# One transfer of eleven tiles for the third weight matrix of an expert, in place of two

## What was changed

`W3_LOADS` becomes one entry of eleven tiles, for every expert but the last (which has its own loads). The one transfer is issued when the last of the four units of the previous `w3` is done, where the first of the two was issued after the second unit and the other one after the fourth. The readers of all four units wait for the one transfer. `ld_down` has one semaphore.

```diff
-W3_LOADS = [(0, 6), (6, FT - 6)]
+W3_LOADS = [(0, FT)]
...
             def next_down(m, e):
                 w = one(w3, e + 1) if is_full(m) else one(w3s, e)
                 for i in range(len(W3_LOADS)):
-                    wait_unused(m - 1, 2, 2 * i + 1)
+                    wait_unused(m - 1, 2, W3_UNITS - 1)
                     load_down(w, i)
...
             def hi_w3(e, u):
                 t0, n = DOWN[u]
                 g = unit_w3(e, u)
-                act.wait_ge(ld_down[u // 2], 16 * (e + 1))
+                act.wait_ge(ld_down[0], 16 * (e + 1))
                 act.wait_ge(used, g - PAIRS_N + 1)
...
             def down_few(e, u):
 
-                pe.wait_ge(ld_down[u // 2], 16 * (e + 1))
+                pe.wait_ge(ld_down[0], 16 * (e + 1))
                 if u == 0 and few_no(e) == 0:
```

## What the kernel has to compute

```python
def _swiglu(x, w1, w2, w3):
    a = x @ w1                              # w1, w2: [512, 1365]
    return a * sigmoid(a) * (x @ w2) @ w3   # w3: [1365, 512]

gate_out = x @ gate_w + routing_bias
top_v, top_i = top_k(gate_out, 4)
chosen = one_hot(top_i, 16).sum(axis=-2)
weights = softmax(where(chosen > 0, gate_out, NEG)) * chosen
out = _swiglu(x, sw1, sw2, sw3)
for e in range(16):
    out = out + _swiglu(x, w1[e], w2[e], w3[e]) * weights[..., e:e + 1]
```

## Baseline

| | |
|---|---|
| median of three runs | 475.81 us (475.42 to 477.18) |
| profiled execution: time, span | 477.71 us, 476.0 us |
| granted TensorE clock, mean | 0.992 |
| TensorE matmul busy, whole span | 461.5 us, 97% |
| TensorE matmul busy, 240.5 to 441.0 us | each stretch of one full and one sparse expert (39.7 to 40.6 us) is busy to its whole length |
| DMA rate in the same stretches | 416, 419, 424, 421, 425 GB/s |
| DMA rate, 200.0 to 240.5 us | 379 GB/s |
| `w3` of a full expert, issue to landing, median | 8.5 us (1536 KB), 9.4 us (1280 KB) |
| `w3` of a sparse expert, the same | 13.3 us (1536 KB), 12.4 us (1280 KB) |
| end of `down_few` to start of the next `down` | 306.33 to 320.90 us, 346.86 to 360.73 us |
| `down_few` of expert 15 | 461.03 to 466.6 us |
| last `down_least` matmuls (line 2099) | begin at 470.95 us |

### Its profile

The page is one execution under the profiler, slowest core; times in us unless marked ns, Lnnn a source line. Parts: engine busy times, 40 slices in busy tenths (PEclk is TensorE's granted clock), DMA queues, the critical chain, the costliest instruction groups (busy, mean ns, idle before and its releaser), DMA issues.

```text
span 476.0 us, 6845 instructions
## 1 busy us (share of the span) xinstructions
PE 461.5 (97%) x2816; PEld 309.5 (65%) x2816; DVE 252.9 (53%) x332; ACT 186.6 (39%) x215; POOL 7.0 (1%) x36
## 2 busy tenths in 40 slices
PE   8989899999999999999999999999999999999996
PEld 4747433456676577667767766766777776677663
DVE  6644440017678473745675376565647467465313
ACT  1020110115667264545453354554535346454110
POOL 2000000002000000000000000000000000000000
PEclk9998899999999999999999999999999999999999
DMA  8999999999959999998999999999999999999994
GB/s 331 427 425 430 426 432 421 424 419 411 425 199 408 418 428 391 414 375 323 424 425 425 396 426 429 406 417 419 429 422 429 420 418 422 426 423 426 423 418 165
DMA packets 20339, 191.79 MB, mean 403 GB/s; under 512 B 2234, under 2 KB 2618, under 8 KB 3796
## 3 DMA queue, kind: packets, MB, share of 16 engines
q1 hardware_dynamic: 20112, 191.21, 96.6%
q10 hardware_dynamic: 196, 0.14, 0.1%
HBM read 191.08 MB, written 0.26 MB: 402 GB/s over the span
## 4 chain that ended last, share of the span: by engine, by line
PE 88%; DMA 5%; DVE 4%; issue 1%; ACT 1%; POOL 0%; SPq 0%; DVEq 0%; ACTq 0%; POOLq 0%
PE ps L1827 17%; PE ps L1849 15%; PE ps L1918 13%; PE ps L1834 8%; PE ps L1937 7%; DMA w_last<-in_w 4%; PE ps L1478 4%; PE ps L1642 3%; PE ps L1897 2%; PE ps L1673 2%; PE ps L1659 2%; PE ps L1471 2%; PE ps L1540 1%; PE ps L1530 1%; PE ps L1561 1%
## 5 line engine op out<-in xcount | busy, mean ns | idle before, releaser
L1059 DVE TENSOR_TENSOR s_lo<-w_all,s_hi 128x1365 fp32r<-128x1365 f32 x52 | 80.1, 1578 | 50.5 <-ACT s_hi L791 50.3
L791 ACT CAST s_hi<-w_all 128x1365 fp32r<-128x1365 f32 x52 | 67.4, 1333 | 32.9 <-DMA w_all<-in_w 24.9
L1827 PE MATMUL ps<-s_hi,xT_hi 128*128 128x512 f32 (+1 forms) x192 | 73.4, 382 | 0.7 <-DVE s_lo L1059 0.6
L1827 PE MATMUL ps<-s_lo,xT_hi 128*128 128x512 f32 (+1 forms) x192 | 70.4, 369 | 0.0
L1849 PE MATMUL ps<-w_all,exS 128*64 128x172 f32 (+1 forms) x416 | 64.3, 455 | 0.0
L804 ACT CAST s_hi<-w_raw 128x1536 fp32r<-128x1536 f32 (+1 forms) x32 | 42.8, 1367 | 44.3 <-DMA w_raw<-in_w 44.3
L1849 PEld LDWEIGHTS ps<-w_all,exS 128*64 128x64 f32 x416 | 28.2, 137 | 35.1 <-issue 35.0
L1073 DVE TENSOR_TENSOR s_lo<-w_raw,s_hi 128x1536 fp32r<-128x1536 f32 (+1 forms) x32 | 51.0, 1615 | 0.0
L1834 PE MATMUL ps<-s_hi,xT_lo 128*128 128x512 f32 (+1 forms) x192 | 50.2, 370 | 0.0
L1827 PEld LDWEIGHTS ps<-s_hi,xT_hi 128*128 128x128 f32 x192 | 36.0, 188 | 13.5 <-issue 4.4
L1937 PE MATMUL ps<-w_raw,hTS 128*64 128x256 f32 x352 | 40.0, 382 | 1.5 <-DMA w_raw<-in_w3s 1.0
(11 more groups left out here) (348 smaller groups left out, 526.7 us busy)
## 6 DMA issues: line engine op xcount, KB each, us to landing
w_all<-in_w SPq DMA_DIRECT2D x49, 1368.0 KB, 12.7
w_set<-in_w SPq DMA_DIRECT2D x15, 2048.0 KB, 24.4
raw_more<-in_w SPq DMA_DIRECT2D x13, 1368.0 KB, 12.5
w_raw<-in_w SPq DMA_DIRECT2D x8, 1536.0 KB, 8.5
w_raw<-in_w3s SPq DMA_DIRECT2D x8, 1536.0 KB, 13.3
w_raw<-in_w SPq DMA_DIRECT2D x8, 1280.0 KB, 9.4
w_raw<-in_w3s SPq DMA_DIRECT2D x8, 1280.0 KB, 12.4
w_all<-in_sw SPq DMA_DIRECT2D x4, 1368.0 KB, 20.1
```

Source lines behind the costliest of these rows:

```text
L791: a.copy(s_hi[pair_of(g)][:, 0:F1], raw[:, 0:F1]).then_inc(hi_ready, 1)
L1059: v.tensor_tensor(s_lo[pair][:, 0:F1], raw[:, 0:F1], s_hi[pair][:, 0:F1].bitcast(F32), ALU.subtract).then_inc(lo_ready, 1)
L1827: mm(bank(i + c0 // D)[:, 0:n], xT_hi[:, k], w[:, c0:c0 + n], start=(k == 0 and w is s_hi[pair_of(g)]), stop=False)
```

## Forecast, written ahead of the run

From 240 to 441 us both TensorE and the DMA queue were taken as nearly full, the end waiting for the last expert's w3. Some 2 us reaching the end plus up to 1.5 us of tail: +3.5 us, 479.3 us, range 476.3 to 484.0.

## Timing with the edit

Slower: a run takes 2.4% more time than it did.

The kernel with one transfer took 486.96 us (median of four executions; 485.41 to 490.88) against 475.62 us for the kernel before, also executed four times beside it: ratio 1.0239, 95% interval 1.0208 to 1.0270, 11.3 us slower. The forecast was 479.3 us with a range up to 484.0. The profiled execution of the new kernel took 485.41 us, its fastest, with a span of 483.7 us and a mean granted clock of 0.993 (0.992 before).

A forecast was written before the change was run, and what follows sets the result against it.

The forecast's parts named there:

- The path: Before a full expert's down: after the whole w3 lands, one cast (1.47), two remainders (3.42) and hT's remainder (0.68), 5.6 us.
- The loss per full expert: From down_few's end to down: 15.4 us against 14.6 or 13.9, losing 0.8 to 1.5 us; seven experts, about 7 us.
- What the end hides: At the kernel's end: DMA backlog ahead of the last w2 and w3, about 5 us, hides most; some 2 us remain.
- The tail of the last sparse expert: In the tail: the last sparse expert's w3, used only when whole, adds up to 1.5 us.
- The strongest other side: At each w3 issue: backlog covers 2.46 us, conversion catches up, tail's 0 to 1 us left, about 476.3 us; same 0.28.

## Review

### Why the prediction was wrong: the wait was seen, but the end did not hide it

The main cause: with one transfer a full expert's `w3` is sent only when the last unit of the previous one is used, and read only when all of it has landed. Its first cast (ScalarE's rounding of the first unit) then starts 9.8 to 10.8 us after the end of the previous `down_few` (TensorE's last use of the buffer). TensorE has 13.8 or 14.5 us of other work to cover both this load and the 5.7 us of conversion behind the first cast's start. TensorE stood still ahead of six of the seven routed full experts (9.1 us by the page, none before), with the same work as before, and the last of them came 9.6 us later. With the change made for the full experts alone the kernel took 486.17 us against 475.77, and with it for the sparse ones alone 478.83. What follows the start of expert 14's `down` (the last full expert's), up to the last `down_least` matmuls, is called the tail here.

- **The path (right).** The prediction said that the first cast would wait for the whole, and that TensorE would wait through one cast, two remainders and `hT_lo`. The chain of the changed kernel runs through just these: 9.57, 1.48, 3.43 and 0.61 us.
- **The loss per full expert (right in kind, sized too small).** Forecast were 15.4 us from the end of `down_few` to `down`, so 0.8 to 1.5 us lost at each of seven, about 7 us (its two figures in turn would give about 8). Measured were 15.5 to 15.8 us at five experts and 16.5 at the last, against 13.8 or 14.5 before: losses of 1.0 to 2.7 us, and none at the first of the seven, where both kernels have 18.5 us. The sum is 9.6 us, 2.6 us more than the 7 forecast.
- **What the end hides (wrong; the step that failed).** The prediction let the DMA queue's backlog ahead of the last weights, put at about 5 us, hide most of this, so that some 2 us reach the end. No row gives these 5 us; what it read was that the chain of before ended in a DMA wait, of 20.7 us. But that a transfer ends last does not say that TensorE has room ahead of it. In the timeline of before, behind expert 14's `down`, TensorE stood still three times:

```profile
461.03 2.81 PE L1937 MATMUL ps<-w_raw,hTS 128*64 128x256 f32 x24 [0.97 <-DMA w_raw<-in_w3s]
...
468.14 0.38 PE L1946 MATMUL ps<-y_hi,spread_hi 128*128 128x256 f32 x1 [0.39 <-DVE y_lo L1282]
...
470.95 1.06 PE L2099 MATMUL ps<-w_last,hT_last 128*32 128x256 f32 x12 [0.79 <-DMA w_last<-in_w]
```

  That is 0.97 + 0.39 + 0.79 = 2.2 us, about the most that a later TensorE could regain. The same stretch with one transfer, from the start of expert 14's `down`:

```profile
448.73 0.47 PE L1918 MATMUL ps<-s_hi,hT_hi 128*128 128x512 f32 x1 [2.65 <-DVE hT_lo L1294]
...
469.78 2.81 PE L1937 MATMUL ps<-w_raw,hTS 128*64 128x256 f32 x24 [0.50 <-DMA w_raw<-in_w3s]
...
476.89 0.39 PE L1946 MATMUL ps<-y_hi,spread_hi 128*128 128x256 f32 x1 [0.52 <-DVE y_lo L1282]
```

  The wait for the last expert's `w3` is gone and that for the last sparse one is halved, so behind `down` the tail is 1.5 us shorter (21.1 us against 22.6). But this `down` took 9.48 us in place of 7.97, at a lower granted clock behind the 2.65 us in which TensorE stood still, a cost that no step of the prediction had. The tail was 30.6 us in both kernels: on balance nothing was hidden where 5 us were forecast. With the change for the full experts alone, where the sparse expert's wait is gone too, the tail was 0.5 us shorter (30.1 us), behind a `down` just as slow. The 9.6 us and no hiding put the time at 475.8 + 9.6 = 485.4 us, the changed kernel's fastest execution; 1.6 us of the median lie beyond what this profile places. Of the 7.7 us between forecast and median, 5 are this step and 2.6 the loss per expert; the tail's 1.5 us, below, go the other way, and the 1.6 us stay open.
- **The tail of the last sparse expert (about right alone, not a sum with the rest).** Up to 1.5 us was forecast for using its `w3` only when whole, on top of the rest. With the sparse experts changed alone the tail was 3.4 us longer: TensorE waited 3.71 us in place of 0.97, and the 24 matmuls behind took 4.50 us in place of 2.81, at a lower clock. With all experts changed TensorE came 9.6 us later and waited only 0.5 us there, so this term did not arise.
- **The strongest other side (partly right).** It was that the queue's backlog at each issue covers the 2.46 us by which the first half leaves later, and that only the tail is lost, about 476.3 us. The later issue by itself is nearly covered: with it alone, each half awaited by its own readers, the kernel took 478.39 us (ratio 1.0051). And with the wait for both halves alone, at the old issue times, it took 479.53 us (1.0066). Two transfers, issued late and both awaited, took 488.24 us (1.0288), far more than the 2.6 + 3.8 us of the parts. The two do not add because a limit lies between: the 5.7 us from the first cast to `down` fit into 14.5 us as long as the first cast starts within 8.8 us of the end of `down_few` (within 8.1 us where TensorE has 13.8). The later issue alone puts one of six casts outside that (the casts start at 6.7 to 8.6 us), the wait alone three (7.6 to 9.6 us), the two together all six (9.5 to 9.9 us, or 9.8 to 10.8 us with one transfer).

The size of the transfer is not the cause: cut in two, but issued and awaited as one, it cost no less. From 220 to 430 us the DMA rate was 407 GB/s with one transfer and also with the same two issued and awaited together, and 416 GB/s with the two of before, which are issued and read each by itself. (The lower rate fits the same loads spread over a longer loop; no run shows it apart.) The Trainium skill's page "Perfetto Trace Analysis", section "DMA Optimizations", says that larger DMAs saturate HBM better, with examples of a few KB, and that splitting may allow some to start sooner. These traces agree with the second, and show no gain in rate from 2816 KB in place of 1536 and 1280.

### What to carry to other kernels

A buffer that is refilled as soon as it is free makes a loop: last use, issue, landing, conversion, next use. Before its steps are coarsened, add up this loop (here 0.2 + 9.6 + 5.7 us) and set it against the work that the busiest engine has in the same time (13.8 or 14.5 us); what is over is paid at every turn. To count on a backlog at the end to hide such a loss, first add up the idle time of the busiest engine in the tail: it is about the most that can be hidden, however long the last DMA wait of the chain is. The stall itself can also cost clock behind it (1.5 us here).

### What the runs showed of the hardware that had not been expected

A stall of TensorE also cost speed behind it. Ahead of expert 14's `down` in the changed kernel TensorE stood still for 2.65 us, and in the matmuls that followed the granted clock fell. It was 0.57 on average over the first stretch below and 0.50 from 449.9 to 452.9 us, the lower of its two levels (1.2 GHz, against 2.4); in the second stretch it was 1.00 again:

```profile
449.50:452.50 3.00, 3.00 (x9) 2.35 (x8) 2.95 (x4) 0.71 (x2) 0.00 (x0) 0.57 1.00 420
453.50:456.50 3.00, 3.00 (x15) 2.42 (x14) 0.00 (x0) 0.00 (x0) 0.00 (x0) 1.00 1.04 423
```

This `down` took 9.48 us; the five ahead of it in that trace, behind losses of 1.0 to 2.0 us, took 7.94 to 7.95. With the full experts changed alone TensorE stood still for 2.36 us at the same place, and this `down` took 9.48 us as well. With the sparse experts changed alone, the clock was 0.57 on average in the 4 us behind the 3.71 us wait, and 0.50 from 462.5 to 465.5 us:

```profile
461.80:465.80 4.00, 4.00 (x22) 2.39 (x24) 0.00 (x0) 0.00 (x0) 0.00 (x0) 0.57 0.96 396
```

The Trainium skill's page "TensorE: Matmul & The Clock Gate", section "Part 1: The HAM clock gate", gives the array 1.2 GHz when it has been idle and 2.4 GHz when it has been busy. These traces agree on the two levels; in the slow stretch of the changed kernel the longest matmuls of `down` took 0.63 us in place of 0.39.
